# The first attention on pairs of heads: row-tiled scores, and three identity products ahead of each wait for the probabilities

### Which function is being tuned?

```python
kv_dca = (y_dca @ Wkv_dca + bkv_dca).reshape(b, DCA, 2, H, HD)
k_dca, v_dca = _ln(kv_dca[:, :, 0], kn_dca_w, kn_dca_b), kv_dca[:, :, 1]
q = _ln((x @ Wq + bq).reshape(b, s1, H, HD), qn_w, qn_b)
kv = jnp.concatenate([y_main @ Wk + bk, y_main @ Wv + bv], axis=-1).reshape(b, s2, H, 2 * HD)
k, v = _ln(kv[..., :HD], kn_w, kn_b), kv[..., HD:]
ctx = _attn(qT, k, v) + DCA_WEIGHT * _attn(qT, k_dca, v_dca)      # two softmaxes, scale HD ** -0.5
return ctx @ Wo + bo                                              # all fp32
```

### What does the change do?

The change rewrites the first attention. A slot now holds a pair of heads, 16 slots in all; the two scores of a pair are products over 32 rows each, from different rows of the array, into two neighbouring banks. The mask of the queries goes away. The 16 dca keys come first among the keys, and ScalarE copies the dca values into place. The probabilities are no longer scaled: the reciprocal sums are spread over 32 columns for each head, transposed, and multiplied into the output of `pv`; the dca probabilities alone are scaled, to the sum of the main ones. ScalarE copies out all transposes. Three 128x128 products with the identity stand in each slot ahead of the wait for the probabilities. The biases of the keys, queries and dca keys are spread by TensorE, the order of the loads and the set-up differ, and GpSimd splits the weights of the second attention right behind its last normalisation. The core of the diff:

```diff
-        head_rows = sb("head_rows", [P, G])
-        probs, probsT = sb("probs", [S, 4, KV]), sb("probsT", [KR, 2, KT, G, S])
+        probs, probsT = sb("probs", [S, 2, 2, KV]), sb("probsT", [KR, 2, KT, G, S])
+        dcas = sb("dcas", [S, 2, 2, ND])
+        spread_r = sb("spread_r", [S, 2, G * HD0])
+        sbank = ctx.enter_context(nc.psum_tensor("a0_s", [P, 4, 512], FP32))
+        ptbank, mbank, obank = [bank("pt0"), bank("pt1")], bank("m"), bank("o")
...
-            sp.wait_ge(d_raw, 2)
-            for b in range(B):
-                sp.dma_start(vals[KR - ND:KR, b, KT - 1, :], vd[b * ND:(b + 1) * ND, :]).then_inc(vd_patch, 16)
-            sp.wait_ge(vd_patch, 16 * B)
...
-                pool.tensor_tensor(qT[:, G * c:G * c + G, :], q_all[:, c % 2, :].unsqueeze(1).broadcast_to([P, G, S]),
...
             pool.wait_ge(w_o, 32)
+            for b in range(B):
+                pool.wait_ge(xn_ready, b + 1)
+                pool.tensor_tensor(x_all[:, b, :], x_all[:, b, :], bias[0:S, BO, :], ALU.add).then_inc(normed, 1)
+            for n, ((loaded, hi, lo), arrived, g) in enumerate(((pre.wk, pre.wk_in, 0), (pre.wq, pre.wq_in, 0), (pre.wk, pre.wk_in, 1))):
                 pool.wait_ge(arrived[g], 16)
+                pool.tensor_copy(hi[:, g, :, :].bitcast(FP32R), loaded[:, g, :, :]).then_inc(kq_steps, 1)
+                pool.wait_ge(kq_steps, 2 * n + 1)
+                pool.tensor_tensor(lo[:, g, :, :].bitcast(FP32R), loaded[:, g, :, :], hi[:, g, :, :], ALU.subtract).then_inc(kq_steps, 1)
+            pool.wait_ge(kq_steps, 6)
...
             def chunk(c, b):
+                act.wait_ge(trs, chunks_so_far(c, b))
+                if b:
+                    act.wait_ge(scores, HP * (b - 1) + 2 * c + 2)
+                act.activation(qT[:, c, :], chunk_bank(c, b)[:, KV:KV + S], ACT.Identity, bias=qb, scale=qw)
+                act.activation(keysT[:, c, main], chunk_bank(c, b)[:, main], ACT.Identity, bias=kb, scale=kw).then_inc(keys_out, 1)
+            def dca_values(b):
+                act.wait_ge(v_out, DCA_VALUES)
+                act.wait_ge(v_out, values_so_far(0, b))
+                act.activation(vals[0:ND, b, 0, :], dvals[32 * b:32 * b + ND, :], ACT.Copy).then_inc(dca_vals, 1)
+            def exp(k):
+                act.wait_ge(maxes, k + 1)
+                if k >= 2:
+                    act.wait_ge(pts, 2 * (k - 1))
+                act.activation(dcas[:, k % 2, :, :], dcas[:, k % 2, :, :], ACT.Exp)
+                for j in range(2):
+                    h = 2 * (k % 2) + j
+                    ins = act.activation(probs[:, k % 2, j, main], sbank[0:S, h, main], ACT.Exp, bias=nmax[:, k % 2, 0, j:j + 1],
+                                         accum_out=sums[:, (k // 2) % 2, 0, h:h + 1])
+                ins.then_inc(exps, 1)
+            def pt_taken(k):
+                n = k // 2
+                if n >= 2:
+                    act.wait_ge(pvs, n - 1)
+                for j in range(2):
+                    act.wait_ge(pts, 2 * k + j + 1)
+                    act.activation(probsT[:, n % 2, :, 2 * (k % 2) + j, :], ptbank[j][0:KR, 0:KT * S].rearrange("p (t s) -> p t s", t=KT), ACT.Copy).then_inc(pt_out, 1)
+                if k % 2:
+                    if n >= 2:
+                        act.wait_ge(o_done, n - 1)
+                    act.activation(shares[:, n % 2, :], ptbank[1][:, KT * S:KT * S + S], ACT.Copy).then_inc(shares_out, 1)
...
+            for k in range(PAIRS):
+                b, s = k // HP, k % HP
+                ahead = b + 1 < B
+                exp(k)
+                if k:
+                    pt_taken(k - 1)
+                if ahead:
+                    if s == 1:
+                        dca_values(0)
+                        take_tokens(b + 1)
+                    if 1 <= s <= 4:
+                        square((K0, K1, QU, K2)[s - 1], b + 1)
+                    if s == 5:
+                        dca_values(b + 1)
+                    if s >= 6:
+                        chunk(s - 6, b + 1)
+                elif s < 2:
+                    chunk(s + 2, b)
+            pt_taken(PAIRS - 1)
...
-                    dve.tensor_scalar(probs[:, h % 4, 0:NM], probs[:, h % 4, 0:NM], rsum[:, h % 4, 0:1], None, ALU.mult)
...
+            def max_(k):
+                dve.wait_ge(scores, k + 1)
+                link.mark(dve.tensor_reduce(nmax[:, k % 2, 1, :], pair_scores(k, dca), AXX, ALU.max, negate=True))
+                dve.tensor_reduce(nmax[:, k % 2, 0, :], pair_scores(k, main), AXX, ALU.max, negate=True)
+                link.wait()
+                dve.tensor_tensor(dcas[:, k % 2, :, :], pair_scores(k, dca), nmax[:, k % 2, 1, :].unsqueeze(2).broadcast_to([S, 2, ND]),
+                                  ALU.add).then_inc(maxes, 1)
+            def last_keys(k):
+                n, mine = (k // 2) % 2, in_group(k)
+                dve.wait_ge(exps, k + 1)
+                link(dve.tensor_reduce(sums[:, n, 1, mine], dcas[:, k % 2, :, :], AXX, ALU.add))
+                link(dve.reciprocal(rsum[:, n, :, mine], sums[:, n, :, mine]))
+                if k % 2:
+                    dve.tensor_copy(spread_r[:, n, :].rearrange("s (g d) -> s g d", g=G), rsum[:, n, 0, :].unsqueeze(2).broadcast_to([S, G, HD0]))
+                for j in range(2):
+                    h = 2 * (k % 2) + j
+                    ins = dve.tensor_scalar(probs[:, k % 2, j, dca], dcas[:, k % 2, j, :], rsum[:, n, 1, h:h + 1], sums[:, n, 0, h:h + 1], ALU.mult, ALU.mult)
+                ins.then_inc(ready, 1)
...
+            def o_out(n):
                 dve.wait_ge(pvs, n + 1)
+                dve.wait_ge(shares_out, n + 1)
+                if n >= NG:
+                    dve.wait_ge(wos, n // NG)
+                dve.tensor_tensor(oT[:, n % NG, :], obank[:, 0:S], shares[:, n % 2, :], ALU.mult).then_inc(o_done, 1)
...
+                if k:
+                    last_keys(k - 1)
+                if k + 1 < PAIRS:
+                    max_(k + 1)
+                if k % 2 and k >= 3:
+                    o_out((k - 3) // 2)
+                if b and s == 4:
+                    x_out(b - 1)
+            last_keys(PAIRS - 1)
+            o_out(GROUPS - 1)
...
+            def broadcast_biases():
+                pe.wait_ge(rows_at, 32)
+                pe.wait_ge(set_, 1)
+                for i in range(3):
+                    pe.matmul(sbank[:, i, :], ones[:, :], rows[:, i, :], start=True, stop=True).then_inc(biases, 1)
...
+            def score(k):
+                b, s = k // HP, k % HP
+                c = s // 2
+                pe.wait_ge(chunk_out, NG * b + c + 1)
+                if k == 0:
+                    pe.wait_ge(v_out, 2)
+                if k == 1:
+                    pe.wait_ge(v_out, 3)
+                    pe.wait_ge(row_steps, raw_at(DK, 0))
+                if k >= 2:
+                    pe.wait_ge(exps, k - 1)
+                for j in range(2):
+                    h = 2 * (s % 2) + j
+                    rows = slice(HD0 * h, HD0 * h + HD0)
+                    ins = pe.matmul(sbank[0:S, h, 0:KV], qT[rows, c, :], keysT[rows, c, :], start=True, stop=True)
+                ins.then_inc(scores, 1)
+            def pt(k):
+                n = k // 2
+                for j in range(2):
+                    if k:
+                        pe.wait_ge(pt_out, 2 * k - 1 + j)
+                    else:
+                        pe.wait_ge(chunk_out, j + 1)
+                    if j == 1 and k % 2 == 0 and n:
+                        pe.wait_ge(shares_out, n)
+                    if j == 0:
+                        keep_warm(pe, ptbank[0], ident, 3)
+                        pe.wait_ge(ready, k + 1)
+                    for t in range(KT):
+                        ins = pe.transpose(ptbank[j][0:KR, t * S:(t + 1) * S], probs[:, k % 2, j, t * KR:(t + 1) * KR], ident[0:S, 0:S])
+                    if j == 1 and k % 2:
+                        ins = pe.transpose(ptbank[1][:, KT * S:KT * S + S], spread_r[:, n % 2, :], ident[0:S, 0:S])
+                    ins.then_inc(pts, 1)
...
+            keep_warm(pe, ptbank[1], ident, WARM)
+            broadcast_biases()
+            keep_warm(pe, ptbank[1], ident, WARM_KEYS)
             pe.wait_ge(pre.ctxT_in[0], 16)
+            pe.wait_ge(centred, 2)
+            keys(0, 0)
+            tokens(0)
+            keys(1, 0)
+            dca_keys()
+            keys(2, 0)
+            pe.wait_ge(w_q, 16)
+            queries(0)
+            pe.wait_ge(w_v, 32)
             for t in range(KT):
+                values(t, 0)
+            chunk(0, 0)
+            chunk(1, 0)
+            score(0)
+            chunk(2, 0)
+            chunk(3, 0)
+            for k in range(PAIRS):
+                b, s = k // HP, k % HP
+                ahead = b + 1 < B
+                if k + 1 < PAIRS:
+                    score(k + 1)
+                if k:
+                    pt(k - 1)
+                if k % 2 and k >= 3:
+                    pv((k - 3) // 2)
```

(243 more changed lines are left out.)

528 lines of the change are left out of this document (136 added, 392 removed).

### What does the profiler show before the change?

How to read it: one execution, slowest core, us unless ns; L and a number is a source line. 1 busy time by engine, 2 the same in 40 slices (tenths; PEclk the granted TensorE clock), 3 DMA queues, 4 the chain that set the end, 5 groups by cost and what they waited for, 6 DMA issues and landing times. The chain is left out here.

```text
span 410.8 us, 6170 instructions; the slowest of 8 cores (400.0 to 410.8 us)
## 1 busy us (share of the span) xinstructions
PE 357.6 (87%) x2095; PEld 274.7 (67%) x2095; DVE 271.6 (66%) x634; ACT 202.0 (49%) x695; POOL 122.7 (30%) x149
## 2 busy tenths in 40 slices
PE   6899839886987999889999999999887878699996
PEld 5324424452455766778788878888776667699974
DVE  1677915979975785876866587667546169598610
ACT  1126611792573683966756676565434162286400
POOL 1034470559203463432222323223022066200000
PEclk9699968996999999999999999999998999699999
DMA  6989940000000001900531030103079162000001
GB/s 166 307 236 269 187 79 0 2 2 0 1 2 1 2 1 34 253 22 0 145 113 52 2 103 2 51 2 102 4 203 319 79 187 89 0 2 2 1 3 43
DMA packets 17171, 31.48 MB, mean 77 GB/s; under 512 B 4722, under 2 KB 5234, under 8 KB 17140
## 3 DMA queue, kind: packets, MB, share of 16 engines
q1 hardware_dynamic: 16372, 30.13, 26.2%
q10 hardware_dynamic: 768, 0.95, 1.0%
HBM read 30.56 MB, written 0.46 MB: 76 GB/s over the span
## 5 line engine op out<-in xcount | busy, mean ns | idle before, releaser
L932 POOL TENSOR_TENSOR a_msq<-a_msq,a_eps 125x4 f32<-125x4 f32 (+1 forms) x32 | 13.1, 411 | 95.1 <-ACT a_squares L959 95.0
L959 ACT ACTIVATE a_squares<-a_proj 125x128 bf16<-125x128 f32 (+1 forms) x112 | 29.7, 292 | 10.5 <-PE a_proj L1294 10.4
L934 POOL TENSOR_TENSOR a_root<-a_msq,neg_half 125x4 f32<-125x4 f32 (+1 forms) x32 | 33.8, 1057 | 2.5
L652 PEld LDWEIGHTS a_pt<-ident,a_probs 112*125 112x125 f32 x96 | 14.3, 194 | 24.8 <-DVE a_probs L563 21.5
L1135 DVE TENSOR_TENSOR a_probsT_lo<-a_pt,a_probsT_hi 125x336 fp32r<-125x336 f32 x31 | 15.5, 500 | 22.5 <-ACT a_probsT_hi L990 22.5
L990 ACT ACTIVATE a_probsT_hi<-a_pt 125x336 fp32r<-125x336 f32 x31 | 14.5, 469 | 28.9 <-PE a_m L1294 23.5
L652 PE MATMUL a_pt<-ident,a_probs 112*125 112x112 f32 x96 | 17.6, 294 | 9.6 <-DVE a_probs L563 6.7
L1104 DVE TENSOR_TENSOR a_kn<-a_proj,a_root 125x512 f32<-125x512 f32 (+1 forms) x28 | 19.3, 689 | 8.8 <-POOL a_root L934 8.7
L959 ACT ACTIVATION_READ_ACCUMULATOR a_squares<-a_proj 125x1 f32 (+1 forms) x112 | 24.8, 224 | 0.0
L562 DVE TENSOR_SCALAR a_probs<-a_probs,a_rsum 112x359 f32<-112x359 f32 x32 | 21.7, 677 | 1.1
L981 ACT ACTIVATE a_probs<-a_s,a_nmax 112x375 f32<-112x375 f32 x32 | 19.1, 596 | 4.0 <-DVE a_nmax L1123 4.0
(11 more groups left out here) (398 smaller groups left out, 1162.4 us busy)
## 6 DMA issues: line engine op xcount, KB each, us to landing
pre_wq_loaded<-in_L_xattn_Wq SPq DMA_DIRECT2D x4, 1024.0 KB, 11.9
a_wo_loaded<-in_L_xattn_Wo SPq DMA_DIRECT2D x4, 1024.0 KB, 9.1
pre_late_w_gate_loaded<-in_L_ffn_W_gate SPq DMA_DIRECT2D x1, 2752.0 KB, 16.0
pre_late_w_up_loaded<-in_L_ffn_W_up SPq DMA_DIRECT2D x1, 2752.0 KB, 22.9
f_w_down_loaded<-in_L_ffn_W_down SPq DMA_DIRECT2D x1, 2560.0 KB, 10.9
pre_wk_loaded<-in_L_xattn_Wk SPq DMA_DIRECT2D x4, 512.0 KB, 8.9
a_wv<-in_L_xattn_Wv SPq DMA_DIRECT2D x4, 512.0 KB, 5.2
a_wq<-in_L_xattn_Wq SPq DMA_DIRECT2D x1, 1024.0 KB, 13.5
```

Of the source, the lines that this page charges most:

```text
L652: ins = pe.transpose(ptbank[0:KR, t * S:(t + 1) * S], probs[:, h % 4, t * KR:(t + 1) * KR], ident[0:S, 0:S])
L934: pool.tensor_tensor(root[0:rows, m % 4, :], msq[0:rows, m % 4, :], neg_half[0:rows, :].broadcast_to([rows, G]), ALU.pow).then_inc(roots, 1)
L959: ins = act.activation(squares[0:rows, m % 4, cols], unit_bank(m)[0:rows, cols], ACT.Square, scale=SCALE, accum_out=msq[0:rows, m % 4, j:j ...
```

### What were the times without the change?

| | us |
|---|---|
| median of 3 runs | 410.94 (410.13 to 418.12) |
| span of the profiled execution, slowest core (core 5) | 410.8 |
| spans of the 8 cores | 400.0 to 410.8 |
| TensorE busy on matmuls | 357.6 (87%) |
| VectorE busy | 271.6 (66%) |
| ScalarE busy | 202.0 (49%) |
| GpSimd busy | 122.7 (30%) |

### Faster or slower?

Run time went up by 2.8%.

| | before | changed |
|---|---|---|
| median, us | 412.10 | 426.46 |
| lowest, us | 410.13 | 420.32 |
| ratio to the kernel before, 95% interval | 1 | 1.0284 (1.018 to 1.0389) |
| profiled execution, slowest core, us | 410.8 | 422.9 |

The change made the kernel 2.8% slower, about 12 us; executions in which one die ran at a lower clock than the other are left out of the ratio, not of the medians. The first instruction of the stage behind the first attention starts at 125.2 us in the mean of the eight cores before and at 137.3 us after: all of the loss lies in the first attention. The first score starts at 37.8 us in the mean before and at 38.2 us after, but on single cores it lies between 35.2 and 39.1 us before and between 36.1 and 40.4 us after, so the set-up shows neither gain nor loss.

What follows compares the result with a forecast made beforehand. The prediction took TensorE to bound the first attention where it flows, apart from two stops. It summed 410.9 - 6.8 - 2.5 - 4 - 4 - 1 = 392.6 us, raised to 394 us for links between engines, range 384 to 404 us.

Steps and rivals of the forecast that it cites:

- two stops that do not belong to its work: First attention: first pv waits 6.83 us for the dca values' DMA; VectorE's wide scaling lasts 3.96 us beside GpSimd.
- all new links from engine to engine: Whole kernel: some links between engines will show, so the sum of 392.6 us becomes 394 us.
- The only rival it gave: First attention: a pair's steps run serially, two pairs in flight; sixteen 6.5 us slots, about 425 us; slower has chance 0.05.
- The stop for the copy by DMA (6.8 us): First pv of the first attention: its wait for the DMA copying the dca values goes, saving 6.8 us.
- The slow clock behind it (2.5 us): Products behind the first pv: four take 3.78 us where 1.89 us is usual; about 2.5 us of slow clock goes.
- VectorE beside GpSimd (4 us): First attention: wide scaling leaves VectorE, but small dca scalings can still wait for GpSimd's splitting; 4 us saved.
- Scores against identity products (net 4 us): First attention: overlapping scores save up to 10 us; 48 identity products cost 12 us, half in waits; net 4 us less.
- The set-up (1 us): Set-up: no mask and queries' weights loaded earlier save 1 us.

### Why was the prediction wrong: VectorE makes the probabilities only after the projection's rows?

The prediction forecast 394 us, 4% faster; the kernel became 2.8% slower.

**Main cause.** In the changed kernel VectorE scales the dca probabilities of a pair one slot later than it could, behind the rows of the next batch entry's projection. It reaches those rows only when TensorE has finished the slot's last product, and TensorE's next transposes wait for the scaling. Product, bias, reduction, sums, scaling, transposes and the next product thus form one chain through both engines. With the scaling moved ahead of the rows, and nothing else changed, the kernel took 403.2 us, 2.1% less than the kernel before and 4.8% less than the changed one. With the scaling moved behind the rows in the kernel before, that one took 420.5 us against 411.4 us. On core 4, seven slots of the first batch entry, from score to score, took 53.1 us in the changed kernel (42.88 to 95.97 us) and 37.0 us with the scaling first (43.03 to 80.07 us): 16 of the 19 us that this moved:

```profile
42.88 0.89 PE L740 MATMUL a_s<-a_keysT,a_qT 32*112 32x375 f32 x4
...
95.97 0.89 PE L740 MATMUL a_s<-a_keysT,a_qT 32*112 32x375 f32 x4
```

```profile
43.03 0.89 PE L738 MATMUL a_s<-a_keysT,a_qT 32*112 32x375 f32 x4
...
80.07 0.89 PE L738 MATMUL a_s<-a_keysT,a_qT 32*112 32x375 f32 x4
```

The stretch from the first score to the first instruction of the next stage, in the mean of the eight cores:

| | length, us | TensorE busy, us | TensorE idle, us | granted clock |
|---|---|---|---|---|
| kernel before | 87.4 | 70.5 | 16.9 | 0.93 |
| changed kernel | 99.1 | 83.0 | 16.1 | 0.90 |
| changed, scaling first | 81.3 | 76.5 | 4.8 | 0.95 |
| changed, no identity products in the slots | 107.9 | 81.5 | 26.4 | 0.78 |
| changed, both | 83.3 | 72.7 | 10.6 | 0.85 |

The order thus cost 17.8 us, 11.3 us of idle time and 6.5 us of the same work at a lower clock, which is more than the whole loss; on four cores 2 to 3 us of the idle time were waits behind GpSimd (below). Beside the kernel before, TensorE did not stand longer: the new waits took the place of the old ones, and what grew is its own work.

**The step that failed.** The prediction read the kernel before as bounded by TensorE with two stops that do not belong to its work, and took those stops out of the sum. For all new links from engine to engine it allowed 1.4 us (392.6 to 394); the waits for probabilities alone were 9.8 to 12.7 us. It did not compare, engine by engine, what stands in each program ahead of the operation that the next slot waits for. The diff showed it: `last_keys(k - 1)` at the head of slot k, behind the rows of slot k - 1, where the kernel before scaled its head's probabilities ahead of the rows. The only rival it gave, the chain of score, maxima, exponentials and transposes with slots of 6.5 us, named an engine-to-engine chain but not this one, and gave it 5%. That chain was not what cost: with two pairs in flight and the scaling first, TensorE no longer waited for probabilities at all. That its 425 us lies close to the 426.5 us measured is luck: seven slots of the first batch entry took 7.6 us on average on core 4, and those of the second 2.8 to 5.3 us.

**The stop for the copy by DMA (6.8 us).** It is gone, as said. But 6.8 us was the slowest core's figure; over the eight cores before the wait was between nothing and 6.8 us, with a median of about 4.3 us (1.5, 2.5, 3.8, 4.8, 5.2, 6.6 and 6.8 us on seven of them, none on the last). The term was sized by one core.

**The slow clock behind it (2.5 us).** Behind the first `pv` the four products took 2.36 us where 3.78 us stood, so part of the term was there. But over the first attention the clock got worse: from 80 to 100 us the granted clock was 0.75 in the mean of the cores in the changed kernel, 0.89 before, and 0.99 with the scaling first. The new stops brought new slow stretches: on core 4, TensorE's own work in the first attention took 82.0 us with the stops and 74.9 us without them.

**VectorE beside GpSimd (4 us).** The narrow scalings wait for GpSimd as the wide ones did: two of 16 columns took 5.53 us beside GpSimd's splitting, where they take 0.49 us elsewhere. Over the stage VectorE's copies and scalings that ran beside the splitting were longer than usual by 6.5 us (5.04, 0.71 and 0.74 us) on the slowest core, against some 10.8 us before. A saving of about 4 us on VectorE is there, but behind the 5.53 us TensorE still stood for 2.69 us. GpSimd is not the main cause: on the four cores of the changed kernel where no two scalings took over 1.2 us, TensorE still waited 9.8 to 10.0 us for probabilities, and on core 5, one of them, the stretch took 97.1 us.

The Trainium skill, page "SBUF — State Buffer", section "Who interferes with whom", says that VectorE's copies and `tensor_scalar` can take a port pair shared with GpSimd, and that whoever issues second is blocked until the other's instruction ends. The trace agrees that VectorE waits for the other's end: the 5.53 us end at 98.07 us, just when GpSimd's next cast does, at 98.05 us. It does not show who issued first: VectorE's first scaling is recorded from 92.54 us and GpSimd's operation from 92.56 us, and yet it is VectorE that waited.

**Scores against identity products (net 4 us).** The scores did overlap: 0.81 us for a pair where two heads took 1.26 us, so 7 us for 16 pairs, within the 10 us allowed. The products cost 0.26 us each, as estimated. Half of their 12.5 us were to fall into waits; with the scaling first there was no wait for probabilities left to hold them, so the term was 5 us more and not 4 us less. The prediction also lacked that they give time back: without them the changed kernel was 2.8% slower, at a granted clock of 0.78 in place of 0.90, and with the scaling first 1.4% slower, at 0.85 in place of 0.95. A part of the 1.4% may be another stop: on seven cores VectorE's scaling then met GpSimd's long operation, and TensorE waited 3.1 to 4.2 us for value rows, where it waited 0.8 us with the products.

**The set-up (1 us).** It does not show: the first score came 0.4 us later in the mean, and with the scaling first, which has the same set-up, 0.3 us earlier.

With the order mended, 403.2 us lies 9 us above the forecast. The table shows on which side these lie. Idle time fell by 12.1 us against the kernel before, close to the 10.8 us (6.8 and 4) that the sum took for the two stops. TensorE's own work was to fall by 6.5 us (2.5 of slow clock, 4 of scores against products) and rose by 6.0 us. No run takes that rise apart; the largest part that the rows show is the products, 12.5 us where the sum has 6.

### What carries over to other kernels?

When a loop is rewritten, write down for each in-order engine what stands ahead of the one operation that releases the next slot, and compare it with the old loop: a small operation (here 0.5 us of scaling) placed behind one that waits for another engine can cost more than the work the rewrite removes. Identity products ahead of a wait are judged by a run without them, and by the clock in its windows, not by their busy time. A term read off the slowest core can be too large for the others; read the same wait on all cores before it goes into a sum.

### What did the runs show of the hardware?

TensorE's clock does not follow its busy share alone. With the scaling first and no identity products, core 0 was busy for 18.7 of 20 us, on 32-row scores, transposes, `pv` and a first output product, and was granted 0.57, mostly the lower of its two levels (1.2 GHz). The clock had fallen before that: the score at 64.73 us took 0.89 us, the one at 70.09 us 1.59 us, after TensorE had stood for 0.87 and 1.88 us around a few short transposes; it stood again for 3.73 us up to 81.28 us. With three products in each slot the same stretch ran at 1.00, the upper level (2.4 GHz), at 19.2 us busy; there TensorE had stood for 1.41 and 0.78 us. The two runs differ in their stops as well as in the products. In the stretch without products the scores still took 1.59 us at 92.43 us, though TensorE had not stood since 81.28 us, and 0.89 us again at 98.20 us, behind the first output products (128 rows, 512 columns).

The Trainium skill, page "TensorE: Matmul & The Clock Gate", Part 4 ("PE-mode transpose"), says that transposes in transpose mode do not count towards the full clock as other products do. The stretch agrees with that as far as it goes, but no run here takes transposes and 32-row scores apart.

Two scores over 32 rows each, in different rows of the array, took 0.81 us in fp32 where one over 128 rows took 0.63 us: they overlap, but not wholly.

A short operation of VectorE can last as long as one of GpSimd beside it: two scalings of 16 columns took 5.53 us where 0.49 us is the usual, beside a subtraction of 4.50 us and a cast of 1.04 us on GpSimd.
